# Eight batches through attention and two expert layers: the loops over the middle batches written out

**Trace summary.** How to read it: one execution, slowest core, us unless ns; L and a number is a source line. 1 busy time by engine, 2 the same in 40 slices (tenths; PEclk the granted TensorE clock), 3 DMA queues, 4 the chain that set the end, 5 groups by cost and what they waited for, 6 DMA issues and landing times.

```text
span 1657.4 us, 23055 instructions
## 1 busy us (share of the span) xinstructions
PE 1389.7 (84%) x7248; PEld 932.2 (56%) x7248; DVE 1225.0 (74%) x2637; ACT 858.9 (52%) x1486; POOL 497.7 (30%) x391
## 2 busy tenths in 40 slices
PE   3458888888888888888888898888499999999997
PEld 2334565564565455456556555445377667666765
DVE  5978878877877886886887787523767867877775
ACT  3224754573574474475457357345355555555553
POOL 4000150060051033015006006005345545544554
PEclk8579999999988998998998999888699999999999
DMA  4000000000000000000000003000000000000000
GB/s 141 12 2 14 12 2 15 2 13 7 7 13 7 7 13 1 13 13 1 13 0 13 8 8 113 7 8 1 17 1 8 7 1 7 7 1 7 7 7 7
DMA packets 14936, 22.38 MB, mean 14 GB/s; under 512 B 7040, under 2 KB 7808, under 8 KB 14208
## 3 DMA queue, kind: packets, MB, share of 16 engines
q1 hardware_dynamic: 14848, 21.43, 4.5%
HBM read 10.66 MB, written 2.10 MB: 8 GB/s over the span
## 4 chain that ended last, share of the span: by engine, by line
PE 38%; DVE 34%; issue 12%; ACT 6%; POOL 5%; DMA 2%; SPq 2%; DVEq 1%; POOLq 0%; ACTq 0%
DVE sc_sb L781 5%; DVE nm L798 5%; PE S L1194 5%; DVE m L779 4%; PE S L1195 4%; PE S L1103 3%; PE S L1105 3%; PE S L1104 3%; DVE sc_sb L767 3%; POOL h_lo L394 3%; PE S L1215 2%; PE V L1103 2%; DVE gu_sb L1042 2%; PE S L1216 2%; PE V L1226 2%
## 5 line engine op out<-in xcount | busy, mean ns | idle before, releaser
L424 POOL TENSOR_TENSOR h_lo<-hs_sb,h_hi 128x512 fp32r<-128x512 f32 x168 | 219.8, 1308 | 234.3 <-ACT h_hi L630 233.8
L494 ACT ACTIVATE scratch<-S 128x1024 f32<-128x1024 f32 (+3 forms) x256 | 173.1, 703 | 194.8 <-PE S L1216 191.8
L798 DVE TENSOR_REDUCE nm<-S 128x2 f32<-128x256 f32 (+3 forms) x256 | 202.7, 821 | 74.5 <-PE S L1195 63.5
L394 POOL TENSOR_TENSOR h_lo<-scratch,h_hi 128x512 fp32r<-128x512 f32 x128 | 170.0, 1337 | 131.5 <-ACT scratch L543 127.8
L1194 PE MATMUL S<-bad,nbig 128*128 128x384 bf16 (+3 forms) x512 | 169.9, 343 | 46.4 <-DVE nm L798 26.3
L1195 PE MATMUL S<-k_g,q_m 128*128 128x384 f32 (+3 forms) x512 | 200.8, 478 | 0.0
L1042 DVE TENSOR_TENSOR gu_sb<-sg_sb,S 128x512 f32<-128x512 f32 x168 | 114.8, 683 | 107.2 <-PE S L1105 65.2
L1216 PE MATMUL S<-q_m,k_g 128*128 128x256 f32 (+3 forms) x512 | 180.5, 430 | 0.0
L1215 PE MATMUL S<-badT,nbig 128*128 128x256 bf16 (+3 forms) x512 | 150.5, 309 | 12.8 <-DVE nm L798 6.5
L622 ACT ACTIVATE sg_sb<-S 128x512 f32<-128x512 f32 x168 | 100.3, 597 | 115.9 <-PE S L1105 115.4
L386 POOL TENSOR_TENSOR ve<-ms,rms_eps 128x4 f32<-128x4 f32 x8 | 4.2, 520 | 504.5 <-ACT aoT L528 504.5
(11 more groups left out here) (242 smaller groups left out, 3347.7 us busy)
## 6 DMA issues: line engine op xcount, KB each, us to landing
q_m<-q_g SPq DMA_DIRECT2D x128, 64.0 KB, 2.0
x_all<-in_x SPq DMA_DIRECT2D x8, 256.0 KB, 2.7
scratch<-in_w SPq DMA_DIRECT2D x2, 1024.0 KB, 5.9
q_m<-nmT SPq DMA_DIRECT2D x128, 2.0 KB, 1.7
out<-yout SPq DMA_DIRECT2D x8, 256.0 KB, 2.0
stage<-in_gate SPq DMA_DIRECT2D x1, 1344.0 KB, 5.6
stage<-in_up SPq DMA_DIRECT2D x1, 1344.0 KB, 8.9
stage<-in_down SPq DMA_DIRECT2D x1, 1344.0 KB, 11.7
```

The costliest lines, as they stand in the source:

```text
L394: nc.gpsimd.tensor_tensor(h_lo[:, n % HR, :], h_sb[:, n % HR, :], h_hi[:, n % HR, :].bitcast(F32), ALU.subtract).then_inc(lo_ready.sem, 1)
L424: nc.gpsimd.tensor_tensor(h2_lo[:, r, :], hs_sb[:, r, :], h2_hi[:, r, :].bitcast(F32), ALU.subtract).then_inc(lo2_ready.sem, 1)
L494: nc.scalar.activation(probs[:, e % 4, :, 0:w], S[:, 2 * p:2 * p + 2, 0:w], ACT.Exp, scale=SCALE)\
L798: nc.vector.tensor_reduce(nm[:, g, i, 2 * p:2 * p + 2], S[:, 2 * p:2 * p + 2, 0:n_i], AX.X, ALU.max, negate=True).then_inc(max_done.sem, 1)
```

**Starting point.**

| what | value |
|---|---|
| time, median of 3 (lowest, highest) | 1656.79 us (1654.15, 1664.13) |
| the profiled execution's own time | 1659.24 us |
| its span | 1657.4 us |
| instructions in it | 23055 |
| PE busy | 1389.7 us (84%) |
| DVE busy | 1225.0 us (74%) |
| ACT busy | 858.9 us (52%) |
| POOL busy | 497.7 us (30%) |
| chain of waits: PE, DVE, issue | 38%, 34%, 12% |
| instruction queues q8 and q14 of the DMA | 29 and 59 packets, 0.48 MB each |

**Task.**

```python
x = x + _layernorm(_L0_attn_ref(_layernorm(x), ...))   # block 1
x = x + _layernorm(_L0_ffn_ref(_layernorm(x), ...))    # block 2

# block 1: attention over chosen keys, then 4 experts (2 per token)
idx_scores = einsum('bth,bths->bts', wI, relu(einsum('bthd,bsd->bths', qI, kI)))
_, topi = top_k(where(causal, idx_scores, NEG), 64)
scores = where(allowed & causal, q @ k.T / sqrt(dh), NEG)      # 16 heads of 8
x = x + (softmax(scores) @ v) @ wo
xn2 = rmsnorm(x, norm2_w)
ff = sum_e wdense[e] * (gelu(xn2 @ w1[e] + b1[e]) @ w2[e] + b2[e])

# block 2: 8 experts of 336, 1 to 6 of them per token
for e in range(8):
    y = (silu(h @ gate_w[e].T) * (h @ up_w[e].T)) @ down_w[e].T
    out = out + scores[..., e:e + 1] * y
```

**Patch.** On each of the four computing engines, both loops become Python loops, which write the same instructions out once for each batch, with constants in place of the loop register. Order, operations, buffers and semaphores stay. Five bodies stand in the place of one in the first half, and six in the place of two in the second. The diff of VectorE; that of POOL, ACT and PE is the same:

```diff
             body(0, False, True, True)
-            with dve.Fori(1, NB - 2) as b:
+            for b in range(1, NB - 2):
                 body(b, True, True, True)
             body(NB - 2, True, True, False)
             body(NB - 1, True, False, False)
...
             blocks(0, 0, False, True)
-            with dve.Fori(1, NB - 2, 2) as b:
-                blocks(b, 1, True, True)
-                blocks(b + 1, 0, True, True)
+            for b in range(1, NB - 1):
+                blocks(b, b % 2, True, True)
             blocks(NB - 1, 1, True, False)
```

More of the change, by code:

```diff
@@ L406, in _ @@
             body(0, False, True, True)
-            with pool.Fori(1, NB - 2) as b:
+            for b in range(1, NB - 2):
                 body(b, True, True, True)
@@ L432, in _ @@
             blocks(0, 0, False, True)
-            with pool.Fori(1, NB - 2, 2) as b:
-                blocks(b, 1, True, True)
-                blocks(b + 1, 0, True, True)
+            for b in range(1, NB - 1):
+                blocks(b, b % 2, True, True)
             blocks(NB - 1, 1, True, False)
@@ L578, in _ @@
             body(0, False, True, True)
-            with act.Fori(1, NB - 2) as b:
+            for b in range(1, NB - 2):
                 body(b, True, True, True)
@@ L641, in _ @@
             blocks(0, 0, False, True)
-            with act.Fori(1, NB - 2, 2) as b:
-                blocks(b, 1, True, True)
-                blocks(b + 1, 0, True, True)
+            for b in range(1, NB - 1):
+                blocks(b, b % 2, True, True)
             blocks(NB - 1, 1, True, False)
@@ L1369, in _ @@
             body(0, False, True, True)
-            with pe.Fori(1, NB - 2) as b:
+            for b in range(1, NB - 2):
                 body(b, True, True, True)
@@ L1462, in _ @@
             blocks(0, 0, False, True)
-            with pe.Fori(1, NB - 2, 2) as b:
-                blocks(b, 1, True, True)
-                blocks(b + 1, 0, True, True)
+            for b in range(1, NB - 1):
+                blocks(b, b % 2, True, True)
             blocks(NB - 1, 1, True, False)
```

**Predicted.** The first half was taken as bound by a dependent chain over all engines, the second by PE. First-half jumps, addresses and second-half jumps gave 1656.8 - 8 - 1 - 1 = 1647 us, range 1639 to 1657 (8 times in 10).

**Outcome.** The kernel now needs 0.61% less time.

| | before | changed |
|---|---|---|
| time, median of 13 runs (lowest, highest) | 1659.06 us (1650.58, 1664.34) | 1649.14 us (1640.91, 1651.41) |
| the profiled execution's own time | 1659.24 us | 1648.84 us |
| its span | 1657.4 us | 1647.0 us |
| instructions in the trace | 23055 | 21287 |
| chain of waits: DVE, PE, issue | 34%, 38%, 12% | 39%, 39%, 6% |

The ratio of the times is 0.9939, with a 95% interval of 0.9919 to 0.9959: about 10 us faster. The computing instructions are as many as before on every engine; the 1768 that are gone are register, branch and semaphore instructions.

What follows compares the result with a forecast made beforehand.

Steps and rivals of the forecast that it cites:

- The jumps of the first half: First half's middle-batch loops: four jumps back, each with 1.8 to 2.0 us on the path, 7 to 8 us saved.
- Constants in place of counts: Semaphore counts in the written-out batches become constants: nothing expected, as a straight batch computes as long as a looped one.
- The two periods that the prediction compared: First-half batch periods: 135.23 us with a jump back in it, 133.39 without, 1.8 us less.
- Fixed addresses: Addresses of x_all fixed in the written-out batches: perhaps 1 us in all.
- The second half: Second-half loops: VectorE stalls 2.43 us, but PE has work in hand; two jumps, 0.5 us each at most, 1 us.
- The rival of the prediction: Eleven written-out batches: a 2.9 us wait for code in each, 1679 us; slower by over 1% had chance 0.06.

**Why the prediction was right in its total and wrong in its parts.**

The main cause of the measured 10 us is VectorE leaving its loops. With VectorE alone written out the kernel took 0.9906 of before; with the other three engines written out and VectorE's loops kept it took 1.0029. The gain is made of three costs of the loop, the jump back, addresses of x_all from a register and semaphore counts from a register, and part of it was lost again between the halves.

**The jumps of the first half: right.** The prediction took the 3.39 us for which VectorE stood at a jump back, saw that only 1.8 to 2.0 us of it lay on the path, and made 7 to 8 us of four jumps. In the traces with jumps VectorE comes to the first index score sum of a batch 1.5 to 2.0 us later than in straight code, 6 to 8 us for four; between the kernel before and the changed one it is 2.1.

**Constants in place of counts: this step failed.** The prediction said "I expect nothing from the semaphore counts becoming constants". A register instruction costs where an engine waits for its own last instruction and the register instruction for the next wait stands behind that wait. VectorE does so in 12 dependent sums a batch: they start 0.46 to 0.48 us apart (tiles of 128x128) in place of 0.385, 5.2 us of VectorE's time over five batches. Putting the register instruction back into straight code brought this distance back; turning two waits round in the loops took it away. By the traces half of it is taken up by waits for TensorE behind the first two row tiles, and about 2.6 us reach the end of the batches. The times of these runs (from 0.9910 to 0.9925 of before with the instruction put in, from 0.9983 to 0.9968 with it taken out, each against the kernel without this one edit) moved by 2.5 us each, which the noise doesn't set apart from nothing; and turning the waits round also slowed 36 sums outside the loops by 0.07 us each. The two periods that the prediction compared could not show it: the one without a jump back, from 806.68 to 940.07 us, lies but for its last 27 us in the loop as well. The view that would have shown it was at hand, the distance between two dependent instructions in a straight batch and in a looped one.

**Fixed addresses: too small.** They were to bring "perhaps 1 us in all". With the address of x_all in a register VectorE loses 0.43 us at the statistics and 0.12 us at the normalization of each middle batch, 2.7 us in five. That is read from the traces and was not tried alone. The three costs add up to 8.4 us of jumps, 2.6 of sums and 2.7 of addresses, 13.7 against the 12.6 us by which the five batches became shorter; that is an estimate from these two traces, and the 1.1 us between stays open.

**The second half: too small.** The two jumps were to cost 0.5 us each, since TensorE has work in hand there. The windows of one batch each, of the kernel before: one without a jump, one with a jump and the one behind it, and again such a pair.

```profile
1254.35:1312.33 57.98, 55.85 (x246) 40.94 (x245) 43.91 (x95) 30.78 (x52) 29.46 (x23) 0.97 0.02 6
1312.33:1371.77 59.44, 57.24 (x251) 41.57 (x249) 43.99 (x95) 30.87 (x52) 29.51 (x23) 0.97 0.01 5
1371.77:1429.60 57.83, 55.10 (x241) 40.59 (x242) 43.78 (x95) 30.77 (x51) 29.47 (x23) 0.97 0.01 5
1429.60:1488.99 59.39, 57.12 (x251) 41.55 (x249) 44.01 (x95) 30.88 (x51) 29.56 (x23) 0.97 0.01 5
1488.99:1545.29 56.30, 53.51 (x241) 39.52 (x242) 43.80 (x95) 30.78 (x51) 29.49 (x23) 1.00 0.01 5
```

A window with a jump has 251 matmuls and the next 241, where a straight batch has 246, so they are taken in pairs. The first pair took 117.27 us, where two batches of the changed kernel take 115.8: 1.5 us for a jump and what the loop costs else in two batches. The second took 115.69, because its last batch ran at a granted clock of 1.00, the 2.4 GHz level throughout, and was 1.5 us shorter for it than the same batch of the first pair at 0.97. So 3 us for two jumps, of which that one batch gave 1.5 back, and the window of the second half shows 1.6. In the other three traces with loops it came out 1.8, 3.4 and 4.9 us longer than in straight code, where it is 392.8 us in all six. The work in hand was worth less than the stall.

**What wasn't foreseen: 5.3 us lost between the halves,** in code that the change leaves alone. A small VectorE subtraction (128x136, `ra_lo`), for which TensorE waits, took 5.93 us in place of 0.28, until a large GpSimd subtraction had ended. With it moved ahead of a large VectorE one (`gate_lo`), the changed kernel took 0.9893 of before in place of 0.9939, while the same edit to the kernel before gave 0.9983, which can't be told from 1. That the loss comes from this hold-up is shown. Why it falls to VectorE with straight code isn't: all three traces with VectorE in straight code and `ra_lo` in its old place had it, both with loops had not, with the same distances between the starts of the instructions, to 0.01 us.

That the total of 1647 us (1649.14 measured) fits is luck. The first half's five batches gained 12.6 us where 9 had been forecast, the second half 1.6 where it was 1, the start of the program, straight code in both kernels, 1.7 by chance, and 5.3 us of loss between the halves had not been seen. Only the jumps of the first half were sized as measured. The rival of the prediction, straight code that has to be brought in while an engine on the path waits, didn't come true in the way described: more code came in (1.34 MB against 0.96), and the middle batches were 12.6 us shorter. A small loss of that kind on the other three engines isn't ruled out, since writing them out alone cost 0.3%.

**What to carry to other kernels.**

A hardware loop on the engine that carries the dependent chain costs more than its jump. Look at the distance between dependent instructions of one engine in the loop and outside it, and put the wait that needs a register computed in front of the engine's wait for itself: in this kernel that alone brought the dependent sums back from 0.475 to 0.385 us apart with the loops kept, while in straight code the same order set them 0.07 us further apart. Then ask which of these delays a later wait takes up: here it was half of them. Write out the engine that stalls, and leave the others: here VectorE alone gave the whole gain.

When a change gives the sum that was forecast, cut both traces at the same instructions all the same. Here a gain larger than forecast and a loss of 5.3 us hid one another, and the loss between the halves was mended by the order of two instructions, worth 0.5%. One window of one trace can be 4 us off by chance: compare each run with the one that differs from it by a single edit, and look for instruction distances that repeat in every batch.

**What the runs showed of the hardware.**

At a jump back VectorE stood still for 2.7 to 3.0 us, while by the trace's records ScalarE and GpSimd went on after 0.2 us and TensorE at once. Between two jumps of the first half VectorE ran 332 instructions, ScalarE 265, GpSimd 61, register and semaphore instructions counted. Around each of these jumps three instruction packets came in, by the DMA view of one of them (507 to 517 us):

```profile
q14 instruction: 3, 0.02, 0.9%
```

At the jump at 373 us one of them, 8 KB, began 1.2 us into the stall; the changed kernel has none at the same place (765 to 775 us). That fits the Trainium skill, "Runtime: NRT & Kernel Launch", section "Instruction fetch mechanics": a taken branch whose target isn't among the blocks held makes the engine wait for a fetch. The profile doesn't say for which engine a packet was, so that VectorE waited for it is argued and not shown; no loop of another length was tried.

A VectorE instruction of 0.28 us was held up for 5.6 us by a GpSimd instruction of 7.6 us in three traces and not in two others, though their recorded starts lay the same distance apart, to 0.01 us.
